# A decoder of two layers: loads in order with at most two outstanding, joint projections, two places for the attention outputs

## The diff under test

- The projections of values and queries are made for all 256 tokens at once (128 columns an instruction in place of 64 or 65), before any product. Values are drained by two ScalarE instructions into separate buffers of the two tiles.
- The divided outputs have a place for each tile; the second is in memory that held values of tile 0. Several small buffers share one array with the values of tile 1, and two memsets on GpSimd move behind the last product. The first expert weights now land where the query weights were, the second where key weights and queries were.
- The loads are cut in smaller pieces, and from the fifth piece of the query and value weights on each waits for the one two before it. Wo comes right behind them, then the context pieces and constants; the first expert weights wait for W1, the second for the cross attention's end of tile 1.
- The lists in `ORDER` are new for all engines (the first line of TensorE's is shown; the step X:1 that needs the context pieces comes at 32 in place of 22).

```diff
-W_CHUNKS = 4
+W_CHUNKS, QV_SEMS = 8, 4
+WO_CHUNKS, F_CHUNKS, G_CHUNKS = 4, 4, 5
...
-    def products(t):
-        return [("out", t, *group) for group in OUT_GROUPS]
-
-    def projections(t):
-        return [use for m in range(HA // 8) for use in (("v", t, m), ("q", t, m))]
-
     keys = [("k", m) for m in range(KU)]
-    first = projections(0)
-    return keys + first[:1] + [("ksum",)] + first[1:] + [("ext",)] + products(0) + projections(1) + products(1)
+    first, *rest = [use for m in range(HA // 8) for use in (("v", m), ("q", m))]
+    return keys + [first, ("ksum",)] + rest + [("ext",)] + [("out", t, *group) for t in range(NT) for group in OUT_GROUPS]
...
 ORDER = {
     "pe": """
-        F:22 X:1 F:4 X:2 F:8 X:1 F:1 E:2 F:1 E:1 F:2 E:2 F:1 E:1 F:1 E:1 F:1 E:1 W0:4 E:1 F:2 E:1 F:1 W0:1 F:3 E:1
-        C0:1 E:1 F:1 C0:1 F:2 E:2 F:1 C0:4 F:2 C0:4 F:2 C0:1 F:2 C0:8 F:2 C0:8 F:1 C0:2 W1:1 C0:1 W1:1 C0:1 W1:1
-        C0:1 W1:1 C0:1 W1:1 C0:4 C1:1 C0:1 C1:1 C0:2 C1:4 C0:5 C1:4 C0:4 C1:1 C0:2 C1:8 C0:1 E:1 C1:7 C0:1 C1:1 E:1
-        C1:2 D0:1 C1:3 D0:1 C1:4 S0:2 C1:4 S0:1 C1:5 S0:2 C1:1 S0:2 C1:1 S0:2 C1:1 S0:1 C1:3 S0:3 C1:1 S0:4 C1:1
-        S0:1 D1:1 S0:7 D1:1 S0:2 S1:1 S0:1 S1:1 S0:1 S1:2 T0:1 S1:2 T0:1 S1:1 T0:1 S1:4 T0:1 S1:4 T0:1 S1:3 T0:1
-        S1:4 T0:1 S1:2 T0:1 S1:2 T0:2 S1:1 T0:1 S1:1 T0:1 S1:1 T0:1 S1:1 T0:5 T1:1 T0:1 T1:2 T0:5 T1:2 T0:1 T1:1
-        T0:4 T1:1 T0:1 T1:3 T0:1 T1:2 T0:1 T1:1 T0:1 T1:1 T0:3 T1:10 T0:1 T1:10 T0:1 T1:3 T0:1 T1:1 T0:1 T1:2
+        F:32 X:1 F:1 X:3 F:5 E:1 F:1 E:1 F:1 E:1 F:1 W0:1 F:1 E:1 W0:1 F:2 E:1 W0:1 E:1 W0:1 E:1 W1:1 E:1 W0:1 W1:1
+        E:2 C0:1 W1:1 E:1 C0:1 E:1 W1:2 E:2 C0:3 C1:1 C0:1 C1:1 C0:4 C1:4 C0:9 C1:3 C0:1 C1:1 C0:6 C1:1 C0:2 C1:2
+        C0:1 C1:5 C0:1 C1:1 C0:1 C1:1 C0:1 C1:7 C0:1 C1:1 C0:3 C1:1 C0:6 C1:1 C0:10 E:1 C1:2 C0:1 E:1 C1:1 D0:1 C1:4
...
         small_sb = sb("small_sb", [P, NSMALL])
-        wqkv_sb = sb("wqkv_sb", [P, 3, HA * HA])
+        n = HA * HA
+        big_sb = sb("big_sb", [P, 4 * n + HALF * VW])
+        wqkv_sb = big_sb[:, n:4 * n].rearrange("p (w n) -> p w n", w=3)
+        q_sb = big_sb[:, 0:2 * n].rearrange("p (u i) -> p u i", i=HA)
+        g_sb = big_sb[:, 0:3 * (E + NSH) * FF].rearrange("p (w n) -> p w n", w=3)
         wo_sb = sb("wo_sb", [P, HA, P])
-        f_sb = wqkv_sb[:, 0, :].rearrange("p (w n) -> p w n", w=2)
-        qv_sb = sb("qv_sb", [P, NC[0] * (HA + VW)])
-        q_sb = qv_sb[:, 0:NC[0] * HA].rearrange("p (u i) -> p u i", i=HA)
-        v_sb = qv_sb[:, NC[0] * HA:].rearrange("p (u j) -> p u j", j=VW)
-        g_sb = qv_sb[:, 0:3 * (E + NSH) * FF].rearrange("p (w n) -> p w n", w=3)
+        f_sb = wqkv_sb[:, 1, :].rearrange("p (w n) -> p w n", w=2)
+        shared_sb = sb("shared_sb", [P, HALF * VW])
+        vs = [a.rearrange("p (u j) -> p u j", j=VW) for a in (big_sb[:, 4 * n:4 * n + HALF * VW], shared_sb[:, :])]
+        taken = [0]
+
+        def shared(*shape):
+
+            n, names = math.prod(shape), "abcd"[:len(shape)]
+            a = shared_sb[:, taken[0]:taken[0] + n]
+            taken[0] += n
+            assert taken[0] <= HALF * VW, taken
+            return a.rearrange(f"p ({' '.join(names)}) -> p {' '.join(names)}", **dict(zip(names, shape)))
...
-        o_sb = sb("o_sb", [P, HA, HALF])
+        o_sb = [sb("o_sb", [P, HA, HALF])[:, :, :],
+                big_sb[:, 4 * HA * HA:4 * HA * HA + HA * HALF].rearrange("p (j u) -> p j u", u=HALF)]
...
-                    _, t, m = use
-                    if kind == "v" and t == 0 and m % (8 // W_CHUNKS) == 0:
-                        pe.wait_ge(sem[f"qv_loaded{m // (8 // W_CHUNKS)}"], 16)
+                    m = use[1]
+                    if kind == "v":
+                        pe.wait_ge(sem[f"qv_loaded{m % QV_SEMS}"], 16 * (m // QV_SEMS + 1))
                     w = "kqv".index(kind)
                     for i in range(8):
                         for h in range(2):
-                            mm = pe.matmul(double[half(h), i // 4, i % 4 * P:i % 4 * P + NC[t]],
+                            mm = pe.matmul(double[half(h), i // 4, tile(i % 4)],
                                                   wqkv_sb[:, w, (8 * m + i) * HA:(8 * m + i + 1) * HA],
-                                                  parity(h, t), start=True, stop=True)
+                                                  parity(h), start=True, stop=True)
...
-                    act.activation(v_sb[:, 0:NC[t], 8 * m:8 * m + 8], by_head(double, NC[t]),
-                                         ACT.Copy).then_inc(sem["front_act_drained"], 1)
+                    m = use[1]
+                    for t in range(NT):
+                        ins = act.activation(vs[t][:, :, 8 * m:8 * m + 8], by_token(double)[:, half(t), :], ACT.Copy)
+                    ins.then_inc(sem["front_act_drained"], 1)
...
-                    if t == 0 and m == 0:
+                    m = use[1]
+                    if m == 0:
                         dve.wait_ge(sem["front_dve_drained"], dve_drains[n])
-                    ins = dve.scalar_tensor_tensor(q_sb[:, 0:NC[t], 8 * m:8 * m + 8], by_head(double, NC[t]), 0.0,
-                                                         ksum[:, C0[t]:C0[t] + NC[t]].unsqueeze(2).to_broadcast([P, NC[t], 8]),
+                    ins = dve.scalar_tensor_tensor(q_sb[:, :, 8 * m:8 * m + 8], by_token(double), 0.0,
+                                                         ksum[:, :].unsqueeze(2).to_broadcast([P, P, 8]),
...
-                        if t and first == 0:
-                            dve.wait_ge(tsem["w_psum"][0], 1)
-                        ins = dve.tensor_tensor(out_place(first, count), src[:, :, :, 0:HA].rearrange("p h n j -> p j h n"),
+                        ins = dve.tensor_tensor(out_place(t, first, count), src[:, :, :, 0:HA].rearrange("p h n j -> p j h n"),
...
                 for k in range(W_CHUNKS):
-                    sp.dma_start(wqkv_sb[:, 1:3, k * n:(k + 1) * n], w3[:, 1:3, k * n:(k + 1) * n]).then_inc(sem[f"qv_loaded{k}"], 16)
-                sp.dma_start(prep_sb[:, 0:NPREP], prep[:, :]).then_inc(sem["prep_loaded"], 16)
+                    if k >= QV_SEMS:
+                        for before in (k - QV_SEMS, k - 2):
+                            sp.wait_ge(sem[f"qv_loaded{before % QV_SEMS}"], 16 * (before // QV_SEMS + 1))
+                    sp.dma_start(wqkv_sb[:, 1:3, k * n:(k + 1) * n], w3[:, 1:3, k * n:(k + 1) * n]).then_inc(sem[f"qv_loaded{k % QV_SEMS}"], 16)
+                wo3 = w_o.rearrange("p (j n) -> p j n", n=P)
+                n = HA // WO_CHUNKS
+                for k in range(WO_CHUNKS):
+                    for ch in range(2):
+                        if k:
+                            sp.wait_ge(sem[f"wo_loaded{ch}"], 16 * k)
+                        else:
+                            sp.wait_ge(sem[f"qv_loaded{2 + ch}"], 2 * 16)
+                        sp.dma_start(wo_sb[half(ch), k * n:(k + 1) * n, :], wo3[:, k * n:(k + 1) * n, :]).then_inc(sem[f"wo_loaded{ch}"], 16)
+                sp.wait_ge(sem["wo_loaded0"], 16 * WO_CHUNKS)
                 sp.dma_start(ctxT[:, :], ctxT_in[:, :]).then_inc(sem["ctx_loaded"], 16)
                 sp.dma_start(small_sb[:, NFIRST:NMIDDLE], small[:, NFIRST:NMIDDLE]).then_inc(sem["middle_loaded"], 16)
+                sp.wait_ge(sem["wo_loaded1"], 16 * WO_CHUNKS)
+                sp.dma_start(prep_sb[:, 0:NPREP], prep[:, :]).then_inc(sem["prep_loaded"], 16)
                 sp.dma_start(x_in[:, :, :], tokens(x)).then_inc(sem["x_loaded"], 16)
-                for ch in range(2):
-                    sp.dma_start(wo_sb[half(ch), :, :], w_o.rearrange("p (j n) -> p j n", n=P)).then_inc(sem["wo_loaded"], 16)
-                sp.dma_start(small_sb[:, NMIDDLE:], small[:, NMIDDLE:]).then_inc(sem["small_loaded"], 16)
-                sp.wait_ge(sem["front_filled"], KU)
-                sp.dma_start(f_sb[:, :, :], f_w.rearrange("p (w n) -> p w n", w=2)).then_inc(sem["f_loaded"], 16)
+                sp.wait_ge(sem["middle_loaded"], 16)
+                n = (NSMALL - NMIDDLE) // 2
+                sp.dma_start(small_sb[:, NMIDDLE:NMIDDLE + n], small[:, NMIDDLE:NMIDDLE + n]).then_inc(sem["small_loaded0"], 16)
+                sp.wait_ge(sem["prep_loaded"], 16)
+                sp.dma_start(small_sb[:, NMIDDLE + n:], small[:, NMIDDLE + n:]).then_inc(sem["small_loaded1"], 16)
+                sp.wait_ge(sem["small_loaded0"], 16)
+                sp.wait_ge(sem["front_filled"], ends("q", HA // 8 - 1))
+                sp.wait_ge(tsem["w_psum"][1], 1)
+                f3 = f_w.rearrange("p (w n) -> p w n", w=2)
+                n = E * FF // F_CHUNKS
+                for k in range(F_CHUNKS):
+                    if k >= 2:
+                        sp.wait_ge(sem[f"f_loaded{k % 2}"], 16 * (k // 2))
+                    sp.dma_start(f_sb[:, :, k * n:(k + 1) * n], f3[:, :, k * n:(k + 1) * n]).then_inc(sem[f"f_loaded{k % 2}"], 16)
                 sp.wait_ge(sem["front_filled"], ends("out", 1))
```

(99 more changed lines are left out.)

6 lines of the change are left out of this document (removed).

## What the kernel has to compute

```python
q = (x @ Wq).reshape(b, s, 64, 64)
k = (x @ Wk).reshape(b, s, 64, 64)
v = (x @ Wv).reshape(b, s, 64, 64)
q = relu(q) * SCALE
k = relu(k)
kv = einsum('bsid,bsjd->bsdj', k, v)
out = einsum('bsid,bsdj->bsij', q, kv)
q_norm = einsum('bsid,bsd->bsi', q, k.sum(axis=2))
out = out / (q_norm[..., None] + EPS)
return out.reshape(b, s, 64 * 64) @ Wo + bo
```

## The kernel as it stood

| | |
|---|---|
| time, median of 3 runs | 276.02 us (275.4 to 277.47) |
| the profiled execution | 278.15 us, span 276.6 us |
| TensorE matmul busy | 224.8 us, 81% |
| VectorE, ScalarE, GpSimd busy | 141.0, 81.2, 46.6 us |
| mean granted TensorE clock of the cores | 0.892 to 0.927 |
| loaded until 64 us | about 15 MB, 235 GB/s |

### Its profile

One profiled execution on the slowest core, in us unless ns is written; L12 is line 12 of the kernel. 1 busy time (PEld: TensorE's weight loads), 2 busy tenths in 40 slices (PEclk: granted clock), 3 DMA queues, 4 the chain that ended last, 5 costly groups with the idle time before them and its releaser, 6 DMA issues.

```text
span 276.6 us, 8569 instructions; the slowest of 8 cores (266.0 to 276.6 us)
## 1 busy us (share of the span) xinstructions
PE 224.8 (81%) x3722; PEld 188.6 (68%) x3722; DVE 141.0 (51%) x433; ACT 81.2 (29%) x224; POOL 46.6 (17%) x73
## 2 busy tenths in 40 slices
PE   2998156665994999997859999799987699879993
PEld 2887036564774798886747877478865577769992
DVE  2783002542327305695103683557557755868786
ACT  1001003201011103215301434574255123444871
POOL 2000001000016001004200102007222855101001
PEclk9999859957557799999997999959999799999998
DMA  6999999992000000000680000000000000000000
GB/s 146 299 298 259 260 173 211 187 336 91 5 2 2 2 5 2 2 5 2 216 358 6 1 2 0 2 0 2 2 5 0 0 2 2 4 1 0 2 0 20
DMA packets 4149, 20.17 MB, mean 73 GB/s; under 512 B 400, under 2 KB 1296, under 8 KB 3600
## 3 DMA queue, kind: packets, MB, share of 16 engines
q1 hardware_dynamic: 3968, 19.50, 25.8%
q10 hardware_dynamic: 144, 0.13, 0.2%
HBM read 19.50 MB, written 0.13 MB: 71 GB/s over the span
## 4 chain that ended last, share of the span: by engine, by line
PE 56%; DVE 13%; DMA 10%; issue 8%; POOL 4%; ACT 4%; SPq 3%; POOLq 0%; DVEq 0%; ACTq 0%
PE front L174 31%; PE back L174 22%; DMA probsT<-in_ctxT 10%; DVE res L186 2%; PE front L177 2%; PE back L177 1%; POOL mv L183 1%; SPq L1882 1%; SPq L1886 1%; DVE wo_sb L183 1%; DVE qv_sb L189 1%; ACT L419 1%; DVE wqkv_sb L189 1%; DVE wqkv_sb L183 1%; DVE nmax L195 1%
## 5 line engine op out<-in xcount | busy, mean ns | idle before, releaser
L174 PE MATMUL front<-x_inT,wqkv_sb 128*64 128x64 f32 (+2 forms) x1088 | 53.7, 246 | 19.2 <-issue 12.4
L174 PEld LDWEIGHTS front<-x_inT,wqkv_sb 128*64 128x64 f32 (+1 forms) x1088 | 48.5, 153 | 26.0 <-issue 15.4
L183 POOL TENSOR_TENSOR mv<-mv,mhalf 128x1 f32<-128x1 f32 (+1 forms) x15 | 8.2, 550 | 133.3 <-DVE mv L186 133.1
L189 DVE SCALAR_TENSOR_TENSOR qv_sb<-front,ksum 128x520 f32<-128x520 f32 (+1 forms) x16 | 11.0, 688 | 30.9 <-PE front L174 30.8
L180 ACT ACTIVATE qv_sb<-front 128x520 f32<-128x520 f32 (+1 forms) x16 | 9.8, 614 | 56.6 <-PE front L174 56.6
L174 PE MATMUL back<-wqkv_sb 64*64 64x64 f32 (+3 forms) x266 | 13.4, 233 | 0.9 <-DVE wqkv_sb L198 0.4
L174 PE MATMUL front<-wo_sb 64*64 64x64 f32 (+3 forms) x264 | 13.4, 233 | 0.8 <-ACT wo_sb L180 0.5
L174 PE MATMUL front<-qv_sb 64*64 64x66 f32 x516 | 12.9, 267 | 1.2 <-DVE qv_sb L189 1.1
L180 ACT ACTIVATE wo_sb<-front,small_sb 128x128 f32<-128x128 f32 x36 | 11.2, 367 | 9.1 <-PE front L174 9.0
L174 PEld LDWEIGHTS front<-qv_sb 64*64 64x64 f32 x516 | 11.6, 178 | 3.0 <-DVE qv_sb L189 1.6
L174 PEld LDWEIGHTS back<-wqkv_sb 64*64 64x64 f32 (+2 forms) x266 | 11.2, 137 | 3.5 <-DVE wqkv_sb L183 1.4
(11 more groups left out here) (273 smaller groups left out, 416.5 us busy)
## 6 DMA issues: line engine op xcount, KB each, us to landing
wqkv_sb<-in_w_qkv SPq DMA_DIRECT2D x4, 1024.0 KB, 16.1
wo_sb<-in_w_o SPq DMA_DIRECT2D x2, 2048.0 KB, 40.1
qv_sb<-in_g_w SPq DMA_DIRECT2D x1, 3840.0 KB, 13.1
wqkv_sb<-in_w_qkv SPq DMA_DIRECT2D x8, 256.0 KB, 6.9
wqkv_sb<-in_f_w SPq DMA_DIRECT2D x1, 2048.0 KB, 48.8
small_sb<-in_small SPq DMA_DIRECT2D x1, 1231.0 KB, 44.8
probsT<-in_prep SPq DMA_DIRECT2D x1, 608.0 KB, 27.9
small_sb<-in_small SPq DMA_DIRECT2D x1, 560.0 KB, 31.6
```

Source lines behind the costliest of these rows:

```text
L174: return self.holding(self.raw.matmul(*args, **kwargs))
L183: return self.holding(self.raw.tensor_tensor(*args))
L189: return self.holding(self.raw.scalar_tensor_tensor(*args))
```

## Timing with the edit

The edit cost 0.9% of the run time.

Neither the forecast gain nor a gain at all. Over 20 runs of each the kernel before took 275.92 us and the changed kernel 279.15 us; the ratio is 1.009, 95% interval 1.006 to 1.013. The prediction was 245 us (233 to 257).

What follows compares the result with a forecast made beforehand. Until about 68 us TensorE was taken to set the pace, held up by loads. Savings of 19 + 4.4 + 11 = 34 us, less 3 us, gave 245 us, 8 times in 10 between 233 and 257.

Steps and rivals of the forecast that it cites:

- the second half of the kernel keeps its work: Behind the front, only the order of the work was said to shift, which the prediction counted as nothing.
- The clock: Between 62 and 97 us, some 33 us of busy time at mean clock 0.67 would become 22, 11 us less.
- Load waits: Five TensorE idle times between 27 and 66 us, together 19.0 us, would nearly all go through ordered loads.
- the prediction's way to a slower kernel: Two outstanding loads bring only some 80 GB/s, 11.6 MB take 145 us, end near 300 us; slower had chance 0.03.
- Joint projections: In the projections, 512 instructions at 56 ns, 28.9 us, replace 1,024 at 32.5 ns, 33.3 us: 4.4 us less.
- The allowance: 3 us set against the gain: drains, edge-token chain and division have less cross-attention work beside them; expert weights asked for later.

## Afterwards

### Why the forecast 31 us did not arrive

**The main cause: the changed kernel starts the first tile's chain no earlier, and the work of tile 1 that it does bring forward is worth little at the end.** The cross attention of tile 0, its experts and all that follows wait for tile 0's products, W0 and the chain of the edge tokens. On the slowest core these products start at 68 us before and 69 us after, and the first scores at 116.3 and 117.9 us; by the medians of the eight cores the scores start at 110.1 us before and 118.5 us after, 8.4 us later. What ends 36 us earlier (the last product, 97.0 against 133.0 us) belongs to tile 1. The prediction counted every microsecond taken from the front as one taken from the end, and this step failed. So did its claim that the second half of the kernel keeps its work and that the new order there costs nothing: tile 1's projections had stood in that half, between the steps of tile 0's chain. With 14.6 us of them left out of the kernel before, it took 276.8 us against 275.2 us. So they were worth nothing there. Part of that is the clock, which fell without them: on the slowest core TensorE was as busy as before. On the median core it was busy 8.9 us less and ended no earlier (267.8 us against 267.3 us), so there the projections had filled waits. "Nothing" holds for the slowest core: by the medians, from the first expert matmul to the end the changed kernel needs 121.4 us against 127.2 us, so some 6 us did arrive, against 8.4 us lost ahead of the scores.

**The clock, forecast 11 us less.** The prediction gave 11 us for the half clock between 62 and 97 us, from 33 us of busy time at 0.67; the trace has 28.2 us at 0.65. That stretch did get better, 0.86 after, but the clock fell again later. Between 120 and 150 us TensorE was granted 0.94 before and 0.56 after, although it was busy 24.6 us before and 27.2 us after. Between 200 and 220 us it was 0.91 before and 0.54 after on the slowest cores, but 0.80 and 0.70 in the mean of all eight. From 70 us on TensorE's busy time fell by only 5.1 us (181.0 to 175.9 us), while 512 instructions of 32.5 ns, 16.6 us, had left that part; the mean clock there went from 0.91 to 0.84. So about 11 us of TensorE's time, an estimate, went the other way. What TensorE does between 120 and 150 us is mostly scores with 8 or 9 rows, with no projections of tile 1 between them any more; that this is what lowers the clock was not isolated. Some runs bear on it. With the projections left out of the kernel before, the clock between 100 and 120 us fell from 1.00 to 0.61, but TensorE was also busy less there, 14.4 us against 19.3. With tile 1's cross attention put later in the changed kernel the clock was still 0.60 between 120 and 150 us; at 150 to 170 us it rose from 0.91 to 1.00, and the time came down from 277.5 to 275.3 us, which is not clear of the noise. With 32 matmuls added among the scores TensorE was 37.0 us more busy, and the kernel took 36.8 us longer than one without them on the same chip (whose loads were issued without waits): what TensorE takes longer there, the end does too. What the low clock costs in all was not measured, since no run held it at full; 27.2 us at 0.56 would be 15.2 us at the full clock, which bounds it at 12 us in that stretch, an estimate.

In the hole at 50 to 60 us the clock fell too: 8 instructions behind it take 3.75 us, and 1.99 us where the hole is gone. The Trainium skill, "TensorE: Matmul & The Clock Gate", section "What's actually happening", has the default state throttled and activity releasing it, and the trace agrees there. For 120 to 150 us the trace shows no such hole: TensorE was busy 8.4 of the 10 us ahead of it and 91% of the stretch itself, and still had the low level.

**Load waits, forecast 19 us less.** Idle time of TensorE in the first 70 us fell from 26.2 to 16.7 us, by 9.5 us. The prediction had the context pieces land at 49 us with 235 GB/s, just in time; the projections were done at 50 us, and the pieces landed at 59.6 us, behind 4 MB of Wo that nobody needs until 77 us. What was mis-sized is the rate and, a little, the sum: the loads moved 207 GB/s between 25 and 60 us (231 before), and the pieces with all ahead of them are 12.1 MB by the sizes that the profile lists, not 11.6. With these pieces put ahead of Wo, and nothing else changed, the kernel took 269.3 us against 277.5 us. That is the one step whose repair was measured as time. The limit of two outstanding loads was not at fault: with it removed, the pieces landed at 59.3 us against 59.1 us on the same chip, and the products of tile 0 started within 0.3 us of where they did. Nor did it bring the 80 GB/s of the prediction's way to a slower kernel.

**Joint projections, forecast 4.4 us less.** The rate was right, 55 ns against 56 ns. But joining them puts 8 uses of tile 1's work ahead of tile 0's products. Before them stand now 512 instructions at 55 ns, 28.2 us, where tile 0's own 512 at 32.5 ns were 16.6 us: a loss of 11.5 us for tile 0, an estimate for the full clock. That is more than the 9.5 us of idle time that the new order had removed, which is why removing waits did not bring the start of the products forward. No run undid the joining alone.

**The allowance, 3 us against the gain,** was for less cross-attention work beside the chains and for the later expert weights. Less filler was the right item, far too small, and the work that left the second half was tile 1's projections.

### What to carry to other kernels

Find the chain that ends last through the first tile, and count a saving in front of it only as far as that chain's next fixed point (here the first scores) moves; work of another tile that runs beside it may be worth next to nothing, and leaving it out of the old kernel for one run tells what it is worth, if the granted clock is read beside the time. Look at all cores: the slowest one can hide how far the chain moved on the others. Before filler is moved away from a stretch of thin matmuls, look at the granted clock there: the filler may be what keeps it up, which these runs suggest and do not show. In an ordered list of loads, order by first use: 1.5 MB of context pieces and constants behind 4 MB that are needed 17 us later cost 8 us.

### What the runs showed that was not expected

- TensorE was granted half its clock, 1.2 GHz, for most of 30 us while it was busy 91% of the time (0.56 between 120 and 150 us; mean over the cores 0.51 to 0.56 in each 10 us).
- Matmuls over all 128 rows with 128 columns put between matmuls on 8 rows did not lift the clock (0.50 from 130 to 190 us), and cost more than their own time: behind one of them 4 score instructions took 1.22 us in place of about 0.52 us.
- On the first chip, dense stretches were granted 0.81 and not the whole clock (between 30 and 50 us of the kernel with added matmuls on six of the eight cores, 1.00 on cores 4 and 5); 64 instructions of Wo's product took 2.34 us there and 1.98 us on the other chip. By the Trainium skill, "TensorE: Matmul & The Clock Gate", section "Seeing it yourself", a current limit grants 13/16, 0.8125, once three cores of a die run dense matmuls; the level agrees. The rest does not hold on both chips: on the second all eight cores were granted 1.00 in the same stretch, busy 19.2 us or more of its 20.
